# Layernorm's eps as a third statistics triple of the aggregation instead of an addition to the variance

**Profiler page.** How to read it: one execution, slowest core, us unless ns; L and a number is a source line. 1 busy time by engine, 2 the same in 40 slices (tenths; PEclk the granted TensorE clock), 3 DMA queues, 4 the chain that set the end, 5 groups by cost and what they waited for, 6 DMA issues and landing times.

```text
span 124.8 us, 2125 instructions; the slowest of 8 cores (123.4 to 124.8 us)
## 1 busy us (share of the span) xinstructions
PE 103.5 (83%) x708; PEld 75.1 (60%) x708; DVE 94.4 (76%) x215; ACT 69.6 (56%) x137; POOL 42.3 (34%) x75
## 2 busy tenths in 40 slices
PE   5554978989778897989999998997995999999910
PEld 2124967879667542767755685654652688889700
DVE  5439699967996899999999689997587244647462
ACT  4050577856677998968863399978760122305100
POOL 7823189988959206991000000000004400000020
PEclk9975699999999999999999999999999999999998
DMA  3999999999999999997100000000000000000002
GB/s 82 173 288 295 295 305 288 298 311 331 339 323 315 328 323 401 330 340 257 51 0 0 0 0 5 0 3 0 5 0 0 5 8 0 0 0 0 0 0 84
DMA packets 3900, 18.04 MB, mean 145 GB/s; under 512 B 688, under 2 KB 1456, under 8 KB 2992
## 3 DMA queue, kind: packets, MB, share of 16 engines
q0 software_dynamic: 720, 11.01, 27.0%
q1 hardware_dynamic: 3168, 6.87, 19.5%
HBM read 17.62 MB, written 0.26 MB: 143 GB/s over the span
## 4 chain that ended last, share of the span: by engine, by line
PE 49%; DVE 27%; DMA 9%; issue 6%; ACT 4%; SPq 2%; DVEq 0%; POOL 0%; ACTq 0%
PE bank L961 29%; PE score L961 15%; DMA x_sb<-x 9%; DVE score L799 8%; DVE stats L725 3%; PE score L977 3%; SPq L475 2%; DVE xn L756 2%; DVE wq_lo L765 2%; PE bank L977 2%; DVE m_hl L805 2%; DVE xT_lo L783 2%; DVE k_st L779 1%; ACT k_st L647 1%; DVE m_hl L807 1%
## 5 line engine op out<-in xcount | busy, mean ns | idle before, releaser
L526 POOL TENSOR_TENSOR rstd<-var_eps,expo 128x1 f32<-128x1 f32 x12 | 8.1, 672 | 65.1 <-DVE var_eps L733 65.1
L799 DVE CUSTOM_DVE_ANT_0 score<-score,mask_sb 128x512 f32<-128x512 f32 (+3 forms) x32 | 25.7, 847 | 1.7 <-PE score L961 1.6
L668 ACT ACTIVATE prob<-bank 128x512 f32<-128x512 f32 (+2 forms) x40 | 19.9, 558 | 5.6 <-PE bank L961 4.6
L961 PE MATMUL bank<-no_data 128*128 128x512 bf16 x45 | 14.1, 434 | 2.7 <-issue 1.4
L961 PE MATMUL bank<-qT,kT 128*128 128x512 f32 (+3 forms) x64 | 15.7, 336 | 0.5 <-ACT qT L660 0.2
L961 PE MATMUL score<-kT,qT 128*128 128x512 f32 (+1 forms) x48 | 15.3, 399 | 0.8 <-DVE rowmax L799 0.3
L961 PEld LDWEIGHTS bank<-qT,kT 128*128 128x128 f32 x64 | 10.7, 191 | 3.4 <-ACT prob L668 1.7
L977 PE MATMUL bank<-ident_sb,xn 128*128 128x128 f32 x36 | 6.5, 309 | 7.1 <-DVE xn L756 4.5
L977 PEld LDWEIGHTS bank<-ident_sb,xn 128*128 128x128 f32 x36 | 4.3, 154 | 9.7 <-DVE xn L756 6.5
L681 ACT ACTIVATE looked<-w_gu_first 128x1024 bf16<-128x1024 f32 x9 | 9.5, 1057 | 0.2
L961 PEld LDWEIGHTS score<-kT,qT 128*128 128x128 f32 x48 | 7.3, 190 | 3.7 <-issue 3.4
(11 more groups left out here) (141 smaller groups left out, 241.9 us busy)
## 6 DMA issues: line engine op xcount, KB each, us to landing
w_gu_first<-ffn_gu POOLq DMA_DIRECT2D x3, 2048.0 KB, 14.7
w_down<-ffn_down POOLq DMA_DIRECT2D x1, 3584.0 KB, 21.1
x_sb<-x SPq DMA_DIRECT2D x8, 256.0 KB, 10.7
wq_raw<-w_q SPq DMA_DIRECT2D x1, 1024.0 KB, 10.7
wo_raw<-wo SPq DMA_DIRECT2D x1, 1024.0 KB, 14.6
w_gu_last<-ffn_gu POOLq DMA_DIRECT2D x1, 1024.0 KB, 11.6
gate_sc<-gate_scale SPq DMA_DIRECT2D x1, 896.0 KB, 11.8
wkv_raw<-w_kv SPq DMA_DIRECT2D x1, 512.0 KB, 6.1
```

The lines of the kernel that those rows point to most:

```text
L526: nc.gpsimd.tensor_tensor(rstd[:, slot:slot + 1], var_eps[:, slot:slot + 1], expo[:], ALU.pow).then_inc(rstd_ready, 1)
L668: nc.scalar.activation(prob[:, g % CG, PROB_AT[b]:PROB_AT[b + 1]], bank[SHIFTED[turn % 3]][:, ST_FIRST[b]:ST_FIRST[b] + ST_WIDTH[b]], ACT. ...
L799: op = nc.vector.tensor_tensor_reduce(sc, sc, mask_sb[:, S - width:S], 1.0, -3 * BIG, ALU.add, ALU.max, rowmax[:, g, qb:qb + 1])
L961: return nc.tensor.matmul(o, l, r, start=start, stop=stop)
```

**Old kernel.**

| | us |
|---|---|
| median of 3 runs | 127.06 (126.59 to 127.11) |
| the profiled execution's own time | 126.66 |
| its span on the slowest core (core 3) | 124.8 |
| spans of all cores | 123.4 to 124.8 |
| PE busy | 103.5 (83%) |
| DVE busy | 94.4 (76%) |
| ACT busy | 69.6 (56%) |
| POOL busy | 42.3 (34%) |

**Computes.**

```python
def _layernorm(x, axis=-1, eps=1e-05):
    m = jnp.mean(x, axis=axis, keepdims=True)
    v = jnp.var(x, axis=axis, keepdims=True)
    return (x - m) / jnp.sqrt(v + eps)

x = x + _layernorm(attention(_layernorm(x)))
x = x + _layernorm(ffn(_layernorm(x)))
```

**Patch.** The statistics of each slot become nine values instead of six. GpSimd writes the third triple once at the start: count 0, mean 0, and a sum of squares of 512 times eps. The aggregation reads all nine, so that eps is in the variance that it gives. The twelve additions on VectorE and their semaphore are gone, and GpSimd's power reads the variance directly, with a wait on the aggregation. The zero tile no_data shrinks from 512 to 128 columns, and a WARM product reads it four times over by a broadcast access pattern, for the same 512 columns.

```diff
-    dve += [("LN", 0), ("MEAN", 0), ("VAR", 0), ("XN", 0), ("LN", 1), ...
+    dve += [("LN", 0), ("MEAN", 0), ("XN", 0), ("LN", 1), ...
...
             if tile(r + 3):
-                dve += [("MEAN", r + 3), ("VAR", r + 3)]
+                dve.append(("MEAN", r + 3))
...
-        no_data = sb("no_data", [P, BANK], BF16)
+        no_data = sb("no_data", [P, P], BF16)
...
-        stats = sb("stats", [P, NORMS, 6])
+        stats = sb("stats", [P, NORMS, 9])
         mv = sb("mv", [P, NORMS, 2])
-        var_eps = sb("var_eps", [P, NORMS])
...
             def inverse_root(slot):
                 norms[0] += 1
-                pool.wait_ge(var_ready, norms[0])
-                nc.gpsimd.tensor_tensor(rstd[:, slot:slot + 1], var_eps[:, slot:slot + 1], expo[:], ALU.pow).then_inc(rstd_ready, 1)
+                pool.wait_ge(mean_ready, norms[0])
+                nc.gpsimd.tensor_tensor(rstd[:, slot:slot + 1], mv[:, slot, 1:2], expo[:], ALU.pow).then_inc(rstd_ready, 1)
...
+            nc.gpsimd.memset(stats[:, :, 6:8], 0.0).then_inc(eps_ready, 1)
+            nc.gpsimd.memset(stats[:, :, 8:9], HID * EPS).then_inc(eps_ready, 1)
             nc.gpsimd.memset(no_data[:], 0.0).then_inc(const_ready, 1)
...
             def statistics(src, slot):
-                nc.vector.bn_stats(stats[:, slot], src).then_inc(stats_ready, 1)
+                nc.vector.bn_stats(stats[:, slot, 0:6], src).then_inc(stats_ready, 1)
 
             def mean(slot):
+
+                if slot == 0:
+                    dve.wait_ge(eps_ready, 2)
                 dve.wait_ge(stats_ready, slot + 1)
                 nc.vector.bn_aggr(mv[:, slot], stats[:, slot]).then_inc(mean_ready, 1)
-
-            def variance(slot):
-                dve.wait_ge(mean_ready, slot + 1)
-                nc.vector.tensor_scalar(var_eps[:, slot:slot + 1], mv[:, slot, 1:2], EPS, None, ALU.add).then_inc(var_ready, 1)
...
                 for _ in range(count):
-                    mm(bank[b][:], no_data[:, 0:P], no_data[:], True, True)
+                    mm(bank[b].rearrange("p (n c) -> p n c", c=P), no_data[:], no_data[:].unsqueeze(1).broadcast_to([P, BANK // P, P]), True, True)
```

More of the change, by code:

```diff
@@ L103, in schedule @@
     pe.append(("WARM", 9, TURNED[1]))
-    dve += [("LN", 0), ("MEAN", 0), ("VAR", 0), ("XN", 0), ("LN", 1), ("WKV", 0), ("MEAN", 1), ("XN", 1), ("VAR", 1), ("XL", 0), ("LN", 2),
-            ("XL", 1), ("MEAN", 2), ("XN", 2), ("VAR", 2), ("LN", 3), ("WQ", 0), ("MEAN", 3), ("VAR", 3)]
+    dve += [("LN", 0), ("MEAN", 0), ("XN", 0), ("LN", 1), ("WKV", 0), ("MEAN", 1), ("XN", 1), ("XL", 0), ("LN", 2),
+            ("XL", 1), ("MEAN", 2), ("XN", 2), ("LN", 3), ("WQ", 0), ("MEAN", 3)]
     act += [("WKV",), ("XH", 0)]
@@ L362, in decoder_layer @@
         dve_done, pool_done, const_ready = sem("dve_done"), sem("pool_done"), sem("const_ready")
+        eps_ready = sem("eps_ready")
         stats_ready, mean_ready = sem("stats_ready"), sem("mean_ready")
-        var_ready, rstd_ready, xn_ready = sem("var_ready"), sem("rstd_ready"), sem("xn_ready")
+        rstd_ready, xn_ready = sem("rstd_ready"), sem("xn_ready")
         xt_done, xhi_ready, xlo_ready, proj_done = sem("xt_done"), sem("xhi_ready"), sem("xlo_ready"), sem("proj_done")
@@ L737, in mean_var @@
                 mean(slot)
-                variance(slot)
             nc.vector.memset(qT[rows_of(1), 0::2].bitcast(F32), 0.0).then_inc(zeros_ready, 1)
@@ L748, in _ @@
                     mean(item[1])
-                elif kind == "VAR":
-                    variance(item[1])
                 elif kind == "XN":
@@ L841, in _ @@
                     mean(RES)
-                    variance(RES)
                     dve.wait_ge(mean_ready, RES + 1)
```

**Forecast.** Removed additions help only where they stand in a chain or VectorE sets the pace; GpSimd was taken to pace the first stage. 0.2 + 0.07 + 0.07 + 0.1 - 0.1, about 0.35 us, gave 126.7 us, range 126.0 to 127.3.

**Outcome.** Faster: a run takes 0.66% less time than it did.

| | before | after |
|---|---|---|
| median of 23 runs | 127.09 us | 126.74 us |
| the profiled execution's own time | 126.66 us | 126.81 us |
| its span on the slowest core (core 3) | 124.8 us | 125.0 us |
| mean start of the last scaling, eight cores of that execution | 120.99 us | 120.21 us |

The ratio after to before is 0.9934, with a 95% interval of 0.9908 to 0.9959: 0.66% faster, about 0.84 us (0.5 to 1.2 us). The two medians also contain the runs that the ratio leaves out, a few of which reached 135 us after the change, so the ratio decides. The slowest core alone doesn't show the gain: core 3 came late to the last xn (VectorE's subtraction of a tile's mean in the first stage) in the profiled execution after the change, at 32.40 us where the mean of the eight cores is 31.59 us.

A forecast was written before the change was run, and what follows sets the result against it.

The forecast's parts named there:

- In the first stage VectorE's saving of some 0.6 us is worth 0.1 us, since GpSimd sets the pace: First stage: nine additions leave VectorE, but GpSimd, rotating keys and taking powers, loses no work; 0.1 us gained.
- Behind the attention only 0.07 us is gained, since the flag's reduction stands ahead of the scaling: Layernorm behind the attention: power about 0.2 us earlier, but VectorE's flag reduction precedes the scaling; only 0.07 us issue gained.
- Before the subtraction for the feed-forward 0.07 us is gained: Layernorm ahead of the feed-forward: its subtraction again gains about 0.07 us.
- At the end the last scaling gains about 0.2 us: Final layernorm, a pure chain: without the addition the power starts one step earlier, and the waiting scaling gains about 0.2 us.
- The longer aggregation costs 0.1 us over three: Aggregations on the chain: reading nine values is unmeasured, so 0.1 us is taken back for three of them.
- The rival by which it would cost in proportion, 0.27 us: Aggregations: 0.18 us becomes 0.27 us; with GpSimd's two early writes the gains vanish, about 127.3 us; no separate chance given.
- If VectorE does pace the first stage, 126.2 us: First stage: if VectorE sets the pace, its 0.6 us comes on top, giving 126.2 us; no separate chance given.

**Why the prediction was right in its range and wrong in its terms.**

The prediction was 126.7 us, 0.35 us less than before, most likely within 0.5% of it. The measured ratio is 0.9934 (0.9908 to 0.9959), which is about 0.84 us less, and just beyond 0.5%. The median of 126.74 us lies in the range of 126.0 to 127.3 us.

The main cause of the measured gain is not an addition that went. It is that GpSimd no longer gets ahead of VectorE behind the ninth layernorm of the first stage. With two writes more at the head of its list, GpSimd pauses 0.47 us before it fills 768 columns of mask_sb, a tile of the attention's mask. Before, that write began first, and VectorE's last subtraction of a mean took 0.82 us and the start of the query rotation 0.67 us. Now they take 0.48 and 0.42 us. In the mean of eight cores the stretch from that subtraction to VectorE's first step on the attention scores fell from 9.56 to 8.95 us. The kernel before with nothing but the mask_sb write moved to an idle place gave a ratio of 0.9921 (0.9875 to 0.9966) and 8.79 us for the stretch; the changed kernel with all twelve additions put back kept 8.93 us. The kernel before with nothing but two small writes added at the head of GpSimd's list had the pause on all eight cores and 9.08 us for the stretch. The rest of the gain, 0.28 us in the traces, is from the three late layernorms, where an addition that went did count.

Point by point:

- *In the first stage VectorE's saving of some 0.6 us is worth 0.1 us, since GpSimd sets the pace.* That the saving is worth next to nothing held, but the size of the stage was off, because of the collision that the sum had no term for. Up to the last subtraction of a mean, VectorE's nine additions brought nothing: it came 17.18 us behind the statistics of the fourth tile (slot 3) before and 17.38 us after, and single executions differ by as much. With the mask_sb write moved in both, the kernel with the additions took 17.69 us and the one without them 17.63 us. The waits show where the saving went: VectorE waited 1.4 to 1.5 us for ScalarE's key copies (k_st) before, 1.7 to 2.5 us after, and 1.4 us again with all twelve additions put back. ScalarE in turn waited for GpSimd's rotated keys, 1.3 to 2.2 us before and still 1.3 to 1.9 us after on seven cores; on core 3 that wait was gone. With all twelve additions put back the changed kernel had its first score step 26.27 us behind the statistics of slot 3, with none 26.33 us, and before it was 26.74 us.
- *Behind the attention only 0.07 us is gained, since the flag's reduction stands ahead of the scaling.* The step that failed is that this reduction would stay where it was. The addition waited for the aggregation's result, and the flag's first reduction (w_most) behind it waited too. Without the addition w_most follows the aggregation by 0.11 us instead of 0.29, and the flag chain moves along. The last reduction now comes 1.35 us behind the statistics instead of 1.56, and the power starts 1.01 us behind them instead of 1.18. The scaling starts 0.03 to 0.04 us behind the end of the power in both kernels, and so it came 0.18 us sooner, 1.60 us behind the statistics instead of 1.78.
- *Before the subtraction for the feed-forward 0.07 us is gained.* It was 0.06 us.
- *At the end the last scaling gains about 0.2 us.* This step failed: it was 0.04 us, 2.68 instead of 2.72 us behind the last eviction. The power starts 0.17 us earlier against the aggregation, but it now starts almost together with VectorE's subtraction of 512 columns, and ends 0.41 us behind the end of that one, as before. Its 0.73 us became 0.85 us. With the subtraction left out it took 0.56 us, and the scaling came 0.30 us sooner (2.38 instead of 2.68 us). The row of 0.73 us before already held the wait; the 0.56 us of the power behind the attention, where VectorE does nothing wide, was the sign.
- *The longer aggregation costs 0.1 us over three.* It went from 0.18 to 0.20 us for 128x9 in place of 128x6 values, 0.06 us over three. The rival by which it would cost in proportion, 0.27 us, is out.
- *If VectorE does pace the first stage, 126.2 us.* It doesn't, and the size of the gain, 0.84 us, came near to that case for another reason. The gain was more than twice the 0.35 us forecast, so the closeness of 126.7 us to the median of 126.74 us is luck: the sum had 0.16 us too much at the end, 0.11 us too little behind the attention, and nothing for the collision.

The Trainium skill, SBUF — State Buffer, section "Who interferes with whom", says that a tensor_scalar in a two-port mode and a GpSimd instruction exclude each other for a whole instruction, and that the order of issue decides who waits. The trace agrees for the most part: GpSimd's write of mask_sb and VectorE's subtraction took 0.74 and 0.82 us when GpSimd began first, and 1.01 and 0.48 us when VectorE did, by 0.12 us or more. On one core of the kernel with the two small writes alone VectorE began 0.10 us ahead by the profile and was still the one that waited (1.12 us, with 0.74 us for the write).

What stays open: why two more instructions in GpSimd's list make it pause 0.47 us at that place. Two experimental kernels, the changed one with all twelve additions put back and the kernel before with the two small writes, also took 1.3 us more behind the start of the last scaling. Both had a sixth code load within their span, and the six others did not. On all sixteen cores of the two the span ended 1.28 to 1.38 us behind the end of that load, while the load itself took from 0.32 to 1.49 us, so the end follows the load. In the kernel before, the same load starts 1.1 to 1.4 us behind the end of the span. No run took the load away alone.

**What to carry to other kernels.**

Before work is taken off one of two engines that hold each other up, find the instructions of one form whose durations differ. Here these were a subtraction of 0.82 us among ones of 0.48 us, and a power of 0.73 us among ones of 0.56 us, and both came from the other engine. Who starts first was worth more than a 0.15 us instruction. A wide GpSimd write that has no reader nearby belongs where GpSimd idles anyhow. And when a change adds instructions to a list, test the added instructions alone, since their place may do what the change seems to do.

**What the runs showed of the hardware that was not expected.**

- An aggregation of three triples takes 0.20 us, of two 0.18 us, and the next one that doesn't need it can begin 0.11 us behind its start.
- GpSimd's power of 128x1 values takes 0.56 us behind the attention, where VectorE does nothing wide, and 0.73 us and 0.85 us when VectorE's 0.48 us subtraction starts 0.16 us and 0.05 us ahead of it.
- Two GpSimd instructions of 0.12 us each, added at the head of its list, brought a pause of 0.46 to 0.49 us before a write 30 us later, on all eight cores, also where nothing reads what they write. Without them the gap there was 0.11 to 0.13 us.
- A GpSimd write that began 0.12 to 0.16 us behind VectorE's subtraction took 1.00 to 1.03 us instead of 0.74 and left the subtraction at 0.48 us. One that began 0.10 us behind it took 0.74 us, and the subtraction 1.12 us.
- Two kernels with a sixth code load on q14 ran 4.44 and 4.53 us on behind the last scaling; all others 3.11 to 3.18 us. The spans of these two ended 1.28 to 1.38 us behind the end of that load.
